# Expert tiles beside the last three batches' routing, in a fused attention and mixture-of-experts kernel

## What was changed

- The pipeline has 18 steps instead of 22. What was left of batches 13 to 15 (R, S, the residuals of 14 and 15, the output projection of 15) is called from within the tiles, by a table `beside` on each engine; 28 tiles are written out for it, and the rest loop as before. Batch 12 is scattered just ahead of the tiles' sends.
- VectorE keeps the counts of the first 11 batches. From them GpSimd works out the experts and rows of 36 tiles that these counts fill, between steps 16 and 17. VectorE works out the other 35 behind tiles 23 to 25, from the final counts; SyncE waits for the last scatters, and TensorE for this table, ahead of tile 36.
- Transposes and results of the tiles have one bank each instead of two, since the routing keeps the others; the destinations of tile i-2 are computed in `finish`, ahead of its result, no longer ahead of the low part of tile i.
- The probabilities are computed behind the tiles. ScalarE loads its table for logarithm and exponential twice among the tiles, and GELU's again behind each.

The diff, cut to its core (the routines of a step are moved into functions with unchanged bodies):

```diff
-STEPS = B + 6
-TABLE_OPS = 17
+STEPS = B + 2
+EARLY = B - 5
+FULL = 36
+OPEN = 28
+MAGIC = 1.5 * 2 ** 23
+FIRST_OPS, REST_OPS = 21, 19
...
-        gT_ps, y_ps = (xv_ps, st_ps), (out_ps, small)
+        gT_ps, y_ps = xv_ps, small
...
+        def run_tiles(eng, tile, beside, count, rest=None):
+            for i in range(count):
+                tile(i, i % RING, i // RING)
+                if i in beside:
+                    beside[i]()
+            for first, end in ((count, FULL), (FULL, MOE_TILES)):
+                if first == FULL and rest:
+                    rest()
+                if first < end:
+                    with eng.Fori(first // RING, end // RING) as t:
+                        for q in range(RING):
+                            tile(RING * t + q, q, t)
...
 # SyncE
+            sp.wait_ge(first_table, FIRST_OPS)
+            sp.wait_ge(xnT_mm, B)
             for p in range(2):
-                sp.wait_ge(scattered[p], (B // 2) * 2 * NT * 16)
+                sp.wait_ge(scattered[p], ((EARLY + 1 - p) // 2) * 2 * NT * 16)
...
+            beside = {3: lambda: keep_x1(late(B - 2)), 12: lambda: keep_x1(late(B - 1))}
+            for e in range(E):
+                beside[OPEN + e] = lambda e=e: pad_rows_of(e)
+            run_tiles(sp, load_rows, beside, FULL, rest)
...
 # ScalarE
+            def guess_late(j):
+                act.preload_act_table_set("natural_log_exp_and_others")
+                guess(act, "ar", j)
+                act.preload_act_table(ACT.Gelu_apprx_tanh)
...
+            beside = {1: lambda: rows_late(B - 3), 3: lambda: rows_copy(late(B - 3)),
+                      4: lambda: attention_copy(late(B - 1)), 5: squares_and_top, 6: lambda: guess_late(B - 1),
+                      9: lambda: rows_late(B - 2), 11: lambda: rows_copy(late(B - 2)), 12: lambda: guess_late(B),
+                      13: lambda: keep_top(late(B - 2)), 16: lambda: rows_late(B - 1),
+                      18: lambda: rows_copy(late(B - 1)), 20: lambda: keep_top(late(B - 1))}
+            run_tiles(act, tile, beside, OPEN)
...
 # TensorE
-                wait(pe, gT_lo, i - 1)
+                wait(pe, gT_lo, i)
...
-                wait(pe, y_done, i - 1)
+                wait(pe, y_done, i)
...
-            pe.wait_ge(x1_done, B * NT)
-            pe.wait_ge(x2T_sb, B)
-            pe.wait_ge(slots, B * 4)
             pe.wait_ge(m_prod, B * PRODS[NT])
             pe.wait_ge(o_done, B)
-            pe.wait_ge(table, TABLE_OPS)
+            pe.wait_ge(first_table, FIRST_OPS)
...
+            beside = {2: lambda: rows_transposed(late(B - 3)), 3: logits_and_attention,
+                      4: lambda: projection(late(B - 1)), 6: lambda: ranks(late(B - 3)),
+                      10: lambda: rows_transposed(late(B - 2)), 11: lambda: logits_of(late(B - 2)),
+                      14: lambda: ranks(late(B - 2)), 17: lambda: rows_transposed(late(B - 1)),
+                      18: lambda: logits_of(late(B - 1)), 21: lambda: ranks(late(B - 1))}
+            run_tiles(pe, tile, beside, OPEN, rest)
...
 # VectorE, in tile()
-                v.wait_ge(we_done, i * 2 + 1)
-                v.wait_ge(xg_in[q], r * 16 + 16)
-                v.tensor_scalar(second[q][:], xg[q][:, :, D + 1], we[q][:, NUMBER_AT:NUMBER_AT + 1], float(N),
-                                ALU.not_equal, ALU.mult).then_inc(dest_a, 1)
-                v.wait_ge(dest_a, i + 1)
-                wait(v, y_sent[q], r * 32)
-                v.tensor_tensor(dest[q][:], second[q][:], xg[q][:, :, D], ALU.add).then_inc(dest_done, 1)
                 v.wait_ge(gT_sb, i + 1)
                 v.tensor_tensor(xgT_lo[q % 2][:], gT_ps[:, 0:T], ...
                 finish(i - 2, (q - 2) % RING, r - (q < 2))   # now with the six lines above, ahead of y_mm
...
+            beside = {0: lambda: refined_residual(B - 2), 1: lambda: x1_sums(B - 2), 4: lambda: largest_of(B - 3),
+                      5: lambda: choices(late(B - 3)), 7: lambda: slots_of(late(B - 3)),
+                      8: lambda: refine(B - 1, apart_late), 9: lambda: residual(late(B - 1)),
+                      10: lambda: x1_sums(B - 1), 12: lambda: largest_of(B - 2), 13: lambda: choices(late(B - 2)),
+                      15: lambda: slots_of(late(B - 2)), 16: lambda: refine(B, apart_late),
+                      19: lambda: largest_of(B - 1), 20: lambda: choices(late(B - 1)),
+                      22: lambda: slots_of(late(B - 1)), 23: rest_counts, 24: rest_experts, 25: rest_rows,
+                      26: logits_below_top}
+            run_tiles(v, tile, beside, OPEN)
...
 # GpSimd
+            def first_tiles():           # 8 dependent operations on 128 x 8
...
+            def first_rows():            # 13 on up to 128 x 288
+                gp.wait_ge(soft_a, B * 6)
+                gp.wait_ge(qkt_mm, B)
+                t_op(gp.tensor_tensor(early[:, 0], tnum[:, 1:FULL + 1, None].broadcast_to((P, FULL, E)),
+                                      end_full[:, None, :].broadcast_to((P, FULL, E)), ALU.subtract))
...
-            run_steps(gp, step)
+            run_steps(gp, step, {B: lambda: (first_tiles(), first_rows())})
+            send_rows(B - 4, range(2 * NT))
...
+            for j, first, last in ((B - 3, 5, 12), (B - 2, 13, 19), (B - 1, 20, 27)):
+                for n in range(2 * NT):
+                    more = beside.get(min(first + n, last))
+                    beside[min(first + n, last)] = lambda j=j, n=n, more=more: (more and more(), send_rows(j, (n,)))
+            run_tiles(gp, send, beside, OPEN)
```

More of the change, by code:

```diff
@@ L198, in build @@
         k1_ps = small[:, 0:D]
-        y0_ps, y2_ps, half_ps = (small[:, D + HV + k * 2 * NT:D + HV + (k + 1) * 2 * NT] for k in range(3))
         rden = kv_ps[1][:, 0:NT * H].rearrange("p (c h) -> p c h", c=NT)
+        apart, apart_late = ([bank[:, a + k * 2 * NT:a + (k + 1) * 2 * NT] for k in range(3)]
+                             for bank, a in ((small, D + HV), (st_ps, HV + 2 * NT * E + E)))
         inter_ps = small[:, D:D + HV]
@@ L236, in build @@
         below_top, exp_done, probs = sem("below_top"), sem("exp_done"), sem("probs")
-        table, pads_in = sem("table"), sem("pads_in")
+        first_table, rest_table, ends, pads_in = (sem(n) for n in ("first_table", "rest_table", "ends", "pads_in"))
         xg_in, we_done = [sem(f"xg_in{k}") for k in range(RING)], sem("we_done")
@@ L282, in run_steps, with late @@
                     step(stages(2 * t + u, t, u))
+            if B - 1 in between:
+                between[B - 1]()
             for i in range(B, STEPS):
                 step(stages(i, i // 2, i % 2))
[L286 to L293, removed]
+                if i in between:
+                    between[i]()
+        def run_tiles(eng, tile, beside, count, rest=None):
[10 more added lines that the diff above has]
+                            tile(RING * t + q, q, t)
             for i in range(MOE_TILES // RING * RING, MOE_TILES):
                 tile(i, i % RING, i // RING)
+        def late(j):
+            return j, j % 2, j // 2
         def h_ps(p, f):
@@ L322, in step, with keep_x1, load_xr, pad_rows_of @@
                 if "Q" in at:
[L323 to L328, removed]
-                if "O" in at:
[L330 to L333, removed]
+                    keep_x1(at["Q"])
+                if "O" in at:
+                    load_xr(at["O"])
+            def keep_x1(at):
+                j, p, r = at
+                first = tile_of(sp, j)
+                if isinstance(j, int) and j == 0:
+                    sp.wait_ge(w1_lo, 2)
+                wait(sp, x1_done, j * NT + NT)
+                sp.dma_start(x1_all[:, bass.ds(first, NT), :], x1[p][:]).then_inc(x1_kept[p], 16)
+            def load_xr(at):
+                j, p, r = at
+                first = tile_of(sp, j)
+                wait(sp, x1_done, (j - 1) * NT)
+                sp.dma_start(xr[p][:], x_v[:, bass.ds(first, NT), :]).then_inc(xr_in[p], 16)
             run_steps(sp, step)
-            sp.wait_ge(table, 1)
-            for e in range(E):
+            load_xr(late(B - 1))
+            def pad_rows_of(e):
+                sp.wait_ge(ends, 1)
                 end = sp.value_load(end_i[0:1, e:e + 1], min_val=e * CAP, max_val=e * CAP + N)
@@ L341, in _, with rest @@
                              ).then_inc(pads_in, 16)
-            sp.wait_ge(pads_in, 16 * (E + 1))
-            sp.wait_ge(table, TABLE_OPS)
+            def rest():
+                sp.wait_ge(pads_in, 16 * (E + 1))
+                sp.wait_ge(rest_table, REST_OPS)
+                for p in range(2):
+                    sp.wait_ge(scattered[p], (B // 2) * 2 * NT * 16)
+            sp.wait_ge(first_table, FIRST_OPS)
+            sp.wait_ge(xnT_mm, B)
             for p in range(2):
-                sp.wait_ge(scattered[p], (B // 2) * 2 * NT * 16)
+                sp.wait_ge(scattered[p], ((EARLY + 1 - p) // 2) * 2 * NT * 16)
             def load_rows(i, q, r):
```

(206 more changed lines are left out.)

190 lines of the change are left out of this document (68 added, 122 removed).

## The program it belongs to

```python
def attn(x, Wq, bq, Wk, bk, Wv, bv, Wo, bo):          # linear attention, causal
    q, k, v = to_z(x @ Wq.T + bq), to_z(x @ Wk.T + bk), to_z(x @ Wv.T + bv)
    q, k = softplus(q), softplus(k)
    kv = cumsum(k[:, :, :, None] * v[:, :, None, :], axis=1)
    k1 = cumsum(k, axis=1)
    out = einsum('zsD,zsDe->zse', q, kv) / sum(q * k1, axis=-1, keepdims=True)
    return out @ Wo.T + bo

def ffn(x, gate_w, w1, b1, w2, b2):                   # two experts for each token
    p, idx = top_k(softmax(einsum('bsd,ed->bse', x, gate_w)), 2)
    oh = one_hot(idx, 8)
    h = gelu(einsum('bsd,fed,bske->bskf', x, w1, oh) + b1[idx])
    y = einsum('bskf,def,bske->bskd', h, w2, oh) + b2[idx]
    return sum(y * p[..., None], axis=-2)

x = x + layernorm(attn(layernorm(x)))
x = x + layernorm(ffn(layernorm(x)))
```

## The kernel as it stood

| | |
|---|---|
| time, median of 3 | 722.6 us |
| profiled execution: its time, its span | 720.74 us, 718.8 us |
| busy: TensorE, VectorE | 553.1 us (77%), 536.0 us (75%) |
| busy: ScalarE, GpSimd | 442.2 us (62%), 448.8 us (62%) |
| mean granted TensorE clock | 0.907 |

### One profiled run, no edit

The page is one execution under the profiler, slowest core; times in us unless marked ns, Lnnn a source line. Parts: engine busy times, 40 slices in busy tenths (PEclk is TensorE's granted clock), DMA queues, the critical chain, the costliest instruction groups (busy, mean ns, idle before and its releaser), DMA issues.

```text
span 718.8 us, 16200 instructions
## 1 busy us (share of the span) xinstructions
PE 553.1 (77%) x3734; PEld 443.6 (62%) x3735; DVE 536.0 (75%) x1794; ACT 442.2 (62%) x1373; POOL 448.8 (62%) x354
## 2 busy tenths in 40 slices
PE   3498888889888888897551499999999999993000
PEld 1255555555565556554341499999999999993000
DVE  2698999999999999999845355655555655562998
ACT  5786678788777787863332255555555555552875
POOL 0465556888888888888666266666666666664000
PEclk9699999999999999999855599999999999997555
DMA  9100111211222222111222322222222222212774
GB/s 349 44 16 0 45 45 56 75 38 57 75 74 66 70 66 73 36 43 61 89 72 80 100 65 77 78 74 78 64 83 69 67 78 81 71 54 97 239 236 144
DMA packets 53025, 59.02 MB, mean 82 GB/s; under 512 B 7388, under 2 KB 42337, under 8 KB 52736
## 3 DMA queue, kind: packets, MB, share of 16 engines
q1 hardware_dynamic: 44352, 41.60, 18.7%
q0 software_dynamic: 8640, 17.06, 7.2%
HBM read 31.98 MB, written 23.37 MB: 77 GB/s over the span
## 4 chain that ended last, share of the span: by engine, by line
PE 34%; DVE 6%; issue 3%; DMA 3%; ACT 2%; POOL 2%; DVEq 1%; SPq 0%; POOLq 0%; ACTq 0%
PE small L757 8%; PE out_ps L757 8%; PE kv_ps L745 2%; PE kv_ps L746 2%; PE kv_ps L747 2%; PE qk_ps L746 2%; PE qk_ps L745 2%; PE qk_ps L747 2%; POOL bucket L1149 1%; DVE rows L1104 1%; DMA ychoice<-f_abs,dest 1%; PE st_ps L734 1%; PE xv_ps L734 1%; PE st_ps L683 1%; DVE xn L1078 1%
## 5 line engine op out<-in xcount | busy, mean ns | idle before, releaser
L1180 POOL DMA_INDIRECT ychoice<-f_abs,dest x142 | 157.9, 1112 | 99.3 <-issue 73.1
L1149 POOL DMA_INDIRECT bucket<-rows,slot x128 | 125.6, 982 | 41.8 <-issue 41.2
L1138 POOL TENSOR_TENSOR kv<-qk,vx 128x1024 f32<-128x1024 f32 x64 | 127.9, 2002 | 36.8 <-PE kv_ps L633 23.2
L633 PE MATMUL kv_ps<-kv,par 128*128 128x512 f32 x256 | 120.6, 593 | 1.8 <-DVE o L938 1.8
L862 DVE TENSOR_REDUCE num<-prod 128x144 f32<-128x1152 f32 (+1 forms) x64 | 93.1, 1455 | 0.6
L827 DVE TENSOR_TENSOR prod<-kv_ps,qk 128x512 f32<-128x512 f32 x128 | 83.1, 680 | 4.6 <-PE kv_ps L633 3.9
L757 PE MATMUL out_ps<-W,f_exp 128*128 x576 | 70.0, 274 | 0.0
L757 PE MATMUL small<-W,f_ln 128*128 x560 | 68.1, 274 | 0.0
L757 PEld LDWEIGHTS out_ps<-W,f_exp 128*128 128x128 f32 x576 | 67.3, 192 | 0.0
L757 PEld LDWEIGHTS small<-W,f_ln 128*128 128x128 f32 x560 | 65.5, 191 | 0.0
L561 ACT ACTIVATE f_exp<-kv_ps,prod 128x256 f32<-128x256 f32 x144 | 56.5, 474 | 13.3 <-PE kv_ps L747 13.3
(11 more groups left out here) (186 smaller groups left out, 1406.6 us busy)
## 6 DMA issues: line engine op xcount, KB each, us to landing
xe<-bucket SPq DMA_DIRECT2D x36, 132.0 KB
xn<-bucket SPq DMA_DIRECT2D x35, 132.0 KB
xe<-in_x SPq DMA_DIRECT2D x16, 256.0 KB, 3.5
xr<-in_x SPq DMA_DIRECT2D x16, 256.0 KB, 3.0
x_all<-x SPq DMA_DIRECT2D x16, 256.0 KB, 2.4
qkT<-ychoice SPq DMA_DIRECT2D x16, 256.0 KB, 2.9
out<-rows SPq DMA_DIRECT2D x16, 256.0 KB, 2.4
W<-in_wexp SPq DMA_DIRECT2D x1, 2584.0 KB, 11.1
```

Source lines behind the costliest of these rows:

```text
L633: pe.matmul(kv_ps[k][:], tri_s, kv[c % 2][:, k * 512:(k + 1) * 512], start=True, stop=True).then_inc(cum, 1)
L1138: gp.tensor_tensor(kv[c % 2][:].rearrange("p (h e d) -> p h e d", h=H, d=DH), qk[p][:, c, D:2 * D].rearrange("p (h d) -> p h d", h=H)[:, : ...
L1149: gp.indirect_dma_start(out=bucket, out_offset=bass.IndirectOffsetOnAxis(ap=slot[p][:, n:n + 1], axis=0), in_=rows[p][:, n // 2, :], in_of ...
L1180: gp.indirect_dma_start(out=ychoice, out_offset=bass.IndirectOffsetOnAxis(ap=dest[q][:, k:k + 1], axis=0), in_=yv[q][:, k, :], in_offset=N ...
```

## Forecast, written ahead of the run

Latencies of routing, scatters and table, not throughput, were taken to bound the 51 us before the tiles, and TensorE the tiles behind; 722.6 - 43 + 7 + 12 - 2 = 697 us, between 682 and 713.

## Measured

New time over old: 0.9581, so faster.

The changed kernel takes 692.79 us (median of 4 runs, 692.06 to 694.79) beside 723.14 us for the kernel before on the same chip (median of 4, 721.4 to 724.31): a ratio of 0.9581, 95% interval 0.9559 to 0.9603, or 30 us less. The profiled execution has a span of 690.2 us beside 718.8 us. Predicted were 697 us, 682 to 713.

A forecast was written before the change was run, and what follows sets the result against it.

The forecast's parts named there:

- The first tile starts near 362 us, 43 us earlier: Passage from attention to the tiles: early start of 36 tiles removes most of 51 us of latencies, -43 us.
- The table on GpSimd takes 8 to 9 us and delays attention by 6: Ahead of the last two outer products: 21 dependent operations, 8 to 9 us, less 2 to 3 us of slack.
- TensorE spends 7 us on the routing between tiles: Between tiles: TensorE does the routing's transposes and logits, about +7 us.
- GpSimd stalls the tiles by 12 us, which cover what VectorE and ScalarE add: Tiles: 24 scatters add 34 us, some 12 free, ring absorbs about 10; +12 us, covering most of VectorE's and ScalarE's additions.
- The destinations' move saves 1 to 2 us, and one bank costs nothing: Tiles: one wait for an old send leaves the path, perhaps 1 to 2 us; one-bank transposes and results cost nothing.
- Stalls might pull TensorE's clock down: Open tiles: clock at 0.50 for half of 28 adds 48 us, giving 733 us; chance of slower 0.07.

## Looking back

### Why the prediction was right, and which of its terms was not

**The main cause** is the start of the tiles. Before, 51.3 us lay between the end of attention and the first tile; TensorE was busy for 14.6 of them, at a granted clock of 0.50, while three batches were routed and scattered and VectorE built the table of tiles one dependent operation after another. With 36 tiles known from the counts of 11 batches, the first tile starts 0.1 us behind attention, at 362.7 us of the span instead of 405.0: 42.3 us earlier, of which the tiles give back 13.5. That the end follows this start was tried in both directions: held back by 15.5 us, the tiles made the kernel 13.6 us slower; brought forward by 5.9 us, they made it 4.7 us faster. The rest of the change put alone into the kernel before (one bank for transposes and for results, later destinations) gave 722.12 us beside 722.69, no difference.

Point by point:

- *The first tile starts near 362 us, 43 us earlier.* The number was right, 362.7 and 42.3 earlier, but two misses cancelled in it. Attention ended 8.9 us later than before and not 6, and the first transpose followed 0.1 us behind it, where the forecast had left 2.3.
- *The table on GpSimd takes 8 to 9 us and delays attention by 6.* The length was right, 8.8 us. VectorE stood idle for 7.6 us behind it. With the table moved behind the last two outer products, attention ended 6.2 us earlier, and the kernel 4.7 us earlier. So the table's place cost attention the 6 us of the forecast; the 2.7 us beside it, with a wait of 1.0 us that stayed, have no shown cause.
- *TensorE spends 7 us on the routing between tiles.* Right: per batch 0.44 us of transposes, 0.81 of logits and 0.36 of ranks, and once 0.47 and 1.66 for batch 15's attention output, 7.0 in all.
- *GpSimd stalls the tiles by 12 us, which cover what VectorE and ScalarE add.* This is the term that was mis-sized, in both halves. GpSimd was taken at 1.1 + 0.3 us a transfer, 4.2 us for three, against tiles of 3.4 us, so that it would fall behind by more than the ring of four takes up. Measured over the 23 tiles with a scatter were 4.07 us a round against 3.84 us a tile, since the tiles had the routing's own work in them. It did fall behind, from 1.2 us between a result and its send at tile 6 to 6.5 us at tile 29, but by 5.3 us in all, which the ring took up without a wait. The one stall of its making was at tile 18, 1.6 us beyond the routing's work, and went through the pair of row buffers, which the forecast had not looked at. Nothing hid VectorE then: its second table of 20 dependent operations, in three pieces, cost 3.0 us at tiles 25 to 27, the first tiles filled 2.0 us more slowly than before, behind GELU's table load, and smaller stalls came to about 1.3. These are read from the trace; none of them was tried alone, but tiles held back by 15.5 us, behind the end of that load, filled 1.5 us faster.
- *The destinations' move saves 1 to 2 us, and one bank costs nothing.* Two waits of 0.5 and 0.7 us are gone in the trace, 1.2 us. But with one bank for results the very last product waits 0.7 us for VectorE's addition of the result before; the last tile is 1.0 us longer. The two about cancel, and the 722.12 us beside 722.69 for these parts alone are in line with that.
- *Stalls might pull TensorE's clock down.* Those behind the third tile did not: from tile 4 on the granted clock was 1.00 (the 2.4 GHz level), also where TensorE was busy for 8.6 of 10 us. The first two tiles ran mostly at 0.50, after TensorE had been mostly idle for 5 us, but so did the first ones of the kernel before. Larger stalls did lower it: with one more operation on GpSimd beside each of 23 tiles, the clock fell in TensorE's wait of 6.15 us at tile 18, to 0.83 as the mean of 20 us, and the kernel took 713.36 us. So that danger was real, and the kernel as changed stayed clear of it.

The terms measured in the profiled executions: -42.3, +7.0 routing, +3.0 second table, +2.0 slower filling, +1.6 at tile 18, +1.3 small stalls, -1.2 destinations, +1.0 last tile, -0.8 behind it, which is -28.4 of 28.6 us. Forecast were 25.6 us, and the medians differ by 30. The mechanism of the gain was right, but that the sum came out 4 us from the measured time was in part luck: one term was 10 us too dear, and three that it was to cover were each 1 to 3 us too cheap.

### What to carry to other kernels

A phase that needs a full count (a routing table, a sort, a prefix) can begin on what a part of the count already settles; the gain is the latency of the drain, read as the gap between the last work of one phase and the first of the next, less what the merged stretch loses. Whether an engine stalls a merged stretch is decided by its round against the *merged* round, with the other engines' added work in it (4.07 against 3.84 us here, not 4.2 against 3.4), times the number of rounds, against what each ring that waits for it takes up: here the one of depth four took up 5.3 us, and the one of depth two ran out. And work that is put into an in-order queue goes behind the last operation that the critical chain still needs from that queue; 8.8 us of table ahead of two products cost 5 us that its place behind them gave back.

### What the hardware showed beside this

Among the tiles ScalarE goes twice from GELU's table to another and back, and this costs little. The timeline of the kernel after for the second time, at tile 13:

```profile
411.91 1.28 ACT L603 ACT_TABLE_LOAD   x1
413.21 0.30 ACT L436 ACTIVATE nw_ar<-mv_ar,eps_t 128x8 f32<-128x8 f32 x1
413.54 0.21 ACT L438 ACTIVATE nw_ar<-nw_ar 128x8 f32<-128x8 f32 x1
413.77 1.28 ACT L605 ACT_TABLE_LOAD   x1
415.06 0.38 ACT L619 ACTIVATE xgT_hi<-xv_ps 128x256 fp32r<-128x256 f32 x1
```

Each load took 1.28 us, and the next activation started 0.01 to 0.02 us behind its end; the excursion took 3.15 us, and TensorE lost 0.3 us by it. The Trainium skill, "ScalarE: Activation LUTs", section "What ACT_TABLE_LOAD costs", gives 1283 ns for the load and another 1380 ns of drain for every switch. The first figure agrees with the trace; of the drain it shows nothing here, and the measurement decides.

On GpSimd a two-step operation with a scalar was dearer than one of two tensors: 1.18 us beside 0.68 and 0.79 us, each on 128 x 288. A sum of 512 columns put beside each of 23 tiles took 1.08 us, and the transfer behind it followed after 0.17 us instead of 0.30, so that it added 1.03 us a round and not 1.2.
